# Attention loop of a macaron block: one of the gate's two projections, the gating and a row scale change places in their engines' queues

## The chip, the cores and the metric

The kernel runs on one core of one Trainium2 chip. The metric is the device time of one execution in microseconds. "Before" is the median of three timed runs; beside them one execution was taken by the hardware profiler, and all rows shown here are of that one.

## The reference

Eight sequences of 512 tokens with 256 channels, in fp32, go through three layers: half a feed-forward layer with four experts, an attention layer of the RWKV-6 kind, and the feed-forward layer again. Each has a layer norm before it and is added to its input. The attention layer is what the change is about:

```python
xx = shifted(x) - x
mix = tanh((x + xx * time_maa_x) @ time_maa_w1)            # five groups of 32
m = einsum('btsd,sdc->sbtc', mix, time_maa_w2)
xw, xk, xv, xr, xg = (x + xx * (time_maa_s + m[s]) for each s)
r, k, v, g = xr @ Wr, xk @ Wk, xv @ Wv, silu(xg @ Wg)
w = time_decay + tanh(xw @ time_decay_w1) @ time_decay_w2
y = wkv6(r, k, v, w, u)                                    # a scan over tokens, per head
out = (group_norm(y) * g) @ Wo
```

The scan is not run token by token. The products of r and k over blocks of 1, 2, 4, ... 64 tokens are made as bands of a matrix of weights, a level at a time; between two levels VectorE multiplies r and k with the decay over the block.

## The kernel before, in words

The three layers run one after the other. In the profiled execution the attention layer lies between about 390 and 888 us. It is one software pipeline over the eight sequences. Round `i` (`step(i, a, b, c)` in the program of each engine) does three things at once: part `a` prepares sequence i+1 (norm, mixes, projections), part `b` makes the levels and outputs of sequence i, and part `c` finishes sequence i-1 (group norm, gate, output projection, residual, and norm and router of the next feed-forward layer). Round -1 has only `a`, round 0 has no `c`, round 7 has no `a`, round 8 has only `c`; so rounds 1 to 6 are the full ones.

Each engine runs its own queue in the order in which its `step` is written, and waits where a semaphore is behind. TensorE's results go to eight banks of PSUM. The list `FILLS` (L812 to L819) names every result in the order in which TensorE makes it, and `Banks` (L824) deals the banks out in turn; `open` (L869) waits until whoever reads a bank's last content has emptied it. An order changed in `FILLS` thus also changes who shares a bank with whom.

What the change touches, in the order of a full round:

- Levels: `band` on TensorE makes the products of level m (L1454), `double(i, n)` on VectorE multiplies r and k for the next one (L1202; its second instruction also waits for the band before it), `keep_band` (L1230) copies a band under a mask into the weights and so empties its two banks.
- Mix products: `mixes` (L1400) makes eight results `m{s}{c}` (s is W, K, R or V, c the half of the channels) in the order of `ONE_EACH` (all four of c = 0, then of c = 1). VectorE's `mix` (L1235) reads them in the order of `MIXING` (W, K, R, V, both halves of each) and GpSimd's `add_x` (L1115) adds x, ten additions with those of G, and counts `xs_made`. G's products are `m4` (L1425) and `mix_gate` (L1242).
- g: TensorE's `project` of `g0` and `g1` (L1384, with Wg) for the two halves of the channels of sequence i, both after the mix products and ahead of band 8. ScalarE reads each twice (L1676, L1677).
- y: VectorE's statistics, then GpSimd's `group_normalise` (L1132, L1134, L1137), TensorE's transposes `yt` (L1377), ScalarE's copy with weight and bias (L1681), VectorE's gating `yt * gate` (L1329), and TensorE's output projection `o` (L1394, with Wo), which waits for the gating.
- z: VectorE adds `o` to the residual (L1338) and takes statistics (`z_var`); GpSimd's `row_scale` (L1123, L1125) makes scale and offset; ScalarE's `normalise` (L1633) makes `zn`; TensorE transposes it (`zt`) and GpSimd adds half of beta (L1147), after which SyncE stores the rows and loads the next residual.
- ScalarE's `scatter_pairs` (L1644 to L1646) places k and r of sequence i+1 for the levels.

## Time and profile before

| | |
|---|---|
| three timed runs | 1199.98, 1202.03 and 1203.83 us; median 1202.03 us |
| profiled execution, its own time | 1196.78 us |
| its span | 1195.1 us |
| busy over the span | PE 980.1 us (82%), VectorE 791.9 (66%), GpSimd 593.7 (50%), ScalarE 409.9 (34%) |
| granted TensorE clock, mean over the span | 0.922 of full speed |

The profile names the engines PE (TensorE's matmuls), PEld (its weight loads), DVE (VectorE), ACT (ScalarE), POOL (GpSimd) and SP (SyncE). A row of the timeline gives the start in us from the span's start, the duration in us, engine, line and instruction, how often it stands there (one row can join several in succession), and in square brackets how long the engine had been idle and what it had waited for. A fp32 matmul is recorded as two instructions. PEclk is the clock that was granted to TensorE, 1.00 being 2.4 GHz and 0.50 being 1.2 GHz.

### The profile page before, as it was taken

Reading aid. Unit: us, or ns where it says so; the run is one execution under the profiler, and the core shown is the slowest. Engines: PE = TensorE matmul, PEld = TensorE weight load, DVE = VectorE, ACT = ScalarE, POOL = GpSimd, SP = SyncE. Lnnn points to the kernel's source line nnn. Section 1 sums busy time; section 2 is a strip of 40 time slices with the busy share of each in tenths; the row PEclk is TensorE's granted clock in tenths of the full one; section 3 lists DMA queues with packets and bytes.
Section 4 is the critical chain, followed back from the end, with each engine's and each line's share of the span. In section 5 each row is a group of like instructions: output and inputs, shape, how many; then the busy total and the mean of one; then the engine's idle time right before and its main releaser. Section 6 shows DMA issues by size and latency. Waiting matters only on the chain. (4 is left out here: it accounts for less than half of the span.)

```text
span 1195.1 us, 23318 instructions
## 1 busy us (share of the span) xinstructions
PE 980.1 (82%) x7476; PEld 803.0 (67%) x7477; DVE 791.9 (66%) x1756; ACT 409.9 (34%) x748; POOL 593.7 (50%) x774
## 2 busy tenths in 40 slices
PE   4634799999991789898989999997432799999995
PEld 3634699999991357575757566675422699999994
DVE  6766477767772367778777785966339277777774
ACT  1130343443431145261625435341222234343431
POOL 5452466666663513617172734433318266666663
PEclk9999999999996689899989989998655699999997
DMA  7930111121200010020202011010134112121110
GB/s 244 379 121 0 50 56 57 51 64 51 65 28 22 18 36 19 1 73 1 72 0 70 35 35 52 2 55 1 54 112 177 36 50 64 52 64 48 59 43 11
DMA packets 45835, 72.53 MB, mean 61 GB/s; under 512 B 7437, under 2 KB 32461, under 8 KB 45776
## 3 DMA queue, kind: packets, MB, share of 16 engines
q1 hardware_dynamic: 28368, 38.19, 9.3%
q0 software_dynamic: 8960, 25.18, 6.9%
q10 hardware_dynamic: 8448, 8.39, 2.0%
q8 instruction: 35, 0.57, 0.2%
q14 instruction: 24, 0.20, 0.0%
HBM read 48.15 MB, written 25.95 MB: 62 GB/s over the span
## 5 line engine op out<-in xcount | busy, mean ns | idle before, releaser
L695 PE MATMUL ps_y<-wo_high,hidden_t_high 128*128 128x256 f32 x560 | 162.9, 291 | 5.2 <-DVE hidden_t_low L626 5.2
L695 PE MATMUL ps_y<-wo_high,hidden_t_low 128*128 128x256 f32 x560 | 157.0, 280 | 0.0
L695 PE MATMUL ps_y<-wo_low,hidden_t_high 128*128 128x256 f32 x560 | 156.9, 280 | 0.0
L1115 POOL TENSOR_TENSOR x_mixed<-x_mixed,xn_t 128x512 f32<-128x512 f32 x80 | 97.4, 1252 | 43.5 <-DVE x_mixed L1235 39.1
L695 PE MATMUL ps_h<-w_high,xn_t_high 128*128 x280 | 118.4, 423 | 0.4 <-issue 0.3
L1132 POOL TENSOR_TENSOR y_rstd<-y_var,minus_half 128x16 f32<-128x16 f32 x8 | 23.7, 2967 | 177.8 <-DVE y_var L1279 177.8
L695 PE MATMUL ps_h<-w_low,xn_t_high 128*128 x280 | 112.1, 400 | 0.0
L695 PE MATMUL ps_h<-w_high,xn_t_low 128*128 x280 | 111.8, 399 | 0.0
L695 PEld LDWEIGHTS ps_y<-wo_high,hidden_t_high 128*128 128x128 f32 x560 | 106.0, 189 | 6.2 <-issue 6.2
L762 ACT ACTIVATE xn_t_high<-ps_xt 128x256 fp32r<-128x256 f32 x70 | 27.0, 385 | 236.3 <-PE ps_xt L705 236.3
L777 ACT ACTIVATE hidden_t_high<-ps_ht 128x512 fp32r<-128x512 f32 x140 | 76.3, 595 | 91.2 <-PE ps_ht L727 91.2
L695 PEld LDWEIGHTS ps_y<-wo_low,hidden_t_high 128*128 128x128 f32 x560 | 106.1, 190 | 0.0
L695 PEld LDWEIGHTS ps_y<-wo_high,hidden_t_low 128*128 128x128 f32 x560 | 105.9, 189 | 0.0
L573 POOL TENSOR_TENSOR z_rstd<-z_var_eps,minus_half 128x1 f32<-128x1 f32 x70 | 51.1, 730 | 99.2 <-DVE z_var_eps L651 99.2
L769 ACT ACTIVATE stage<-stage 128x512 f32<-128x512 f32 x140 | 86.0, 632 | 31.5 <-DVE stage L639 31.4
L639 DVE TENSOR_TENSOR stage<-ps_h,b 128x512 f32<-128x512 f32 x140 | 89.8, 680 | 9.6 <-PE ps_h L695 9.6
L1202 DVE TENSOR_TENSOR RK<-RK,block_decay 128x1024 f32<-128x1024 f32 x48 | 63.1, 1314 | 43.3 <-PE banks L1454 26.1
L626 DVE TENSOR_TENSOR hidden_t_low<-ps_ht,hidden_t_high 128x512 fp32r<-128x512 f32 x140 | 89.9, 682 | 2.7 <-ACT hidden_t_high L777 2.7
L645 DVE TENSOR_TENSOR stage<-ps_y,stage 128x256 f32<-128x256 f32 x70 | 29.7, 425 | 89.9 <-PE ps_y L695 89.9
L431 PE MATMUL ps_index<-is_tile,is_row 128*128 128x35 f32 x128 | 28.0, 407 | 59.7 <-DVE is_row L474 59.7
L727 PE MATMUL ps_ht<-ident,stage 128*128 128x128 f32 x560 | 73.0, 273 | 2.2 <-ACT stage L769 2.2
L1454 PEld LDWEIGHTS banks<-RK 64*128 64x128 f32 x1024 | 61.0, 191 | 13.8 <-issue 13.1
(202 smaller groups left out, 2301.6 us busy)
## 6 DMA issues: line engine op xcount, KB each, us to landing
stage<-in_L_ffn_W SPq DMA_DIRECT2D x8, 1024.0 KB, 10.1
rows_after_attention<-row_out SPq DMA_DIRECT2D x8, 1024.0 KB, 4.3
x_in<-in_L_attn_x SPq DMA_DIRECT2D x8, 512.0 KB, 4.5
rows_of_x<-xn ACTq DMA_DIRECT2D x8, 512.0 KB, 6.4
rows_of_x<-x_in ACTq DMA_DIRECT2D x8, 512.0 KB, 9.9
b<-in_L_ffn_b SPq DMA_DIRECT2D x8, 512.0 KB, 11.1
x_in<-after_ffn SPq DMA_DIRECT2D x8, 512.0 KB, 3.9
row_out<-after_ffn SPq DMA_DIRECT2D x8, 512.0 KB, 4.0
```

The costliest lines, as they stand in the source:

```text
L431: m = nc.tensor.matmul(pi[:], is_row[:, t, :], is_tile[:, t, :], start=(t == 0), stop=(t == NT - 1))
L573: g.tensor_tensor(rs_z[p][:], ve_z[p][:], sh.lane[:, 0:1], ALU.pow).then_inc(s["z_rstd"], 1)
L626: v.tensor_tensor(ht_low[p][:, n * h:(n + 1) * h, :].rearrange("p k t -> p (k t)"), p_ht[:, n, :], ht_high[p][:, n * h:(n + 1) * h, :].rea ...
L639: v.tensor_tensor(hb[p][:, n * HB:(n + 1) * HB].unsqueeze(1), p_h[:, n, :].unsqueeze(1), sh.b1[:, ds(e), n * HB:(n + 1) * HB], ALU.add).th ...
L645: v.tensor_tensor(z[p], p_y[p][:, 0:C], xn_bo[p], ALU.add).then_inc(s["z_made"], 1)
L695: m = mm.matmul(out_, lhs, rhs, start=first and n == 0, stop=last and n == 3 * len(pairs) - 1)
L727: m = mm.transpose(p_ht[:, n, q * P:(q + 1) * P], hg[p][:, k * P:(k + 1) * P], sh.ident[:])
L769: nc.scalar.activation(hg[p][:, n * HB:(n + 1) * HB], hb[p][:, n * HB:(n + 1) * HB], ACT.Gelu).then_inc(s["h_made"], 1)
L777: nc.scalar.activation(ht_high[p][:, n * h:(n + 1) * h, :].rearrange("p k t -> p (k t)"), p_ht[:, n, :], ACT.Copy).then_inc(s["ht_high_mad ...
L1115: g.tensor_tensor(xs[i][:, c, :], xs[i][:, c, :], xt[:, c, 1:T + 1], ALU.add).then_inc(s["xs_made"], 1)
L1202: v.tensor_tensor(changed(rk), changed(rk if n else near), by_half.unsqueeze(3).to_broadcast([P, 2, blocks, m]), ALU.mult).then_inc(s["mul ...
L1454: i = mm.matmul(ps[:, hl, col:col + HALF].rearrange("p (b m) -> p b m", m=m), rk[r_, 1, hp, t_], rk[r_, 0, hp, t_].rearrange("p (b two m) ...
```

## The change

- TensorE: `g0` is projected between band 4 and the mix products; `g1` stays behind them. `FILLS` follows.
- VectorE: `mix` takes the eight products in the order in which TensorE makes them. The gating of sequence i-1 comes ahead of `keep_band(i, 8)`.
- GpSimd: the row scale of z comes after the sixth of the ten additions (behind W, K and R; V and G follow it), and the addition of half of beta stays behind all.
- ScalarE: the normalisation of z comes behind the scatter of k.

```diff
--- before.py
+++ after.py
@@ -811,8 +811,8 @@
 
 FILLS = [("b", "near0", 2), ("b", "near1", 2), ("a", "xt0", 1), ("a", "xt1", 1), ("b", "p2", 2)]
 FILLS += [("b", "v0", 1), ("b", "v1", 1), ("a", "mixa", 1), ("a", "mixb", 1), ("b", "p4", 2)]
-FILLS += [("a", f"m{s}{c}", 1) for s, c in ONE_EACH]
-FILLS += [("b", "g0", 1), ("b", "g1", 1), ("b", "p8", 2), ("c", "yt0", 1), ("c", "yt1", 1)]
+FILLS += [("b", "g0", 1)] + [("a", f"m{s}{c}", 1) for s, c in ONE_EACH]
+FILLS += [("b", "g1", 1), ("b", "p8", 2), ("c", "yt0", 1), ("c", "yt1", 1)]
 FILLS += [("a", "m4", 2), ("a", "d1", 1), ("c", "o0", 1), ("c", "o1", 1), ("b", "p16", 2)]
 FILLS += [("a", "k0", 1), ("a", "k1", 1), ("b", "p32", 2), ("a", "r0", 1), ("a", "r1", 1), ("c", "zt0", 1)]
 FILLS += [("c", "zt1", 1), ("b", "p64", 2), ("a", "d2", 2), ("b", "kt0", 1), ("b", "kt1", 1)]
@@ -1140,9 +1140,12 @@
                     if c:
                         group_normalise(i - 1)
                     if a:
-                        add_x(i + 1, MIXING + [(G_, c) for c in range(CC)])
+                        add_x(i + 1, MIXING[:6])
                     if c:
                         row_scale(1, "z_var", "z_rstd", "z_scale", "zn_made", i - 1)
+                    if a:
+                        add_x(i + 1, MIXING[6:] + [(G_, c) for c in range(CC)])
+                    if c:
                         upto(pool, "zn_made", i)
                         g.tensor_tensor(xr, xr, sh.half_beta[:].unsqueeze(1).to_broadcast([P, TB, C]), ALU.add
                                         ).then_inc(s["row_made"], 1)
@@ -1318,15 +1321,16 @@
                         keep_band(i, 4)
                     if a:
                         bk.filled(dve, "v1", i)
-                        mix(i + 1, MIXING)
+                        mix(i + 1, ONE_EACH)
                     if b:
                         double(i, 3)
-                        keep_band(i, 8)
                     if c:
                         dve.wait_ge(s["gate_made"], i)
                         bk.emptied(dve, "yt0", i - 1)
                         bk.emptied(dve, "yt1", i - 1)
                         v.tensor_tensor(yt[:], yt[:], gate[:], ALU.mult).then_inc(s["gated"], 1)
+                    if b:
+                        keep_band(i, 8)
                     if a:
                         bk.filled(dve, "g1", i)
                         mix_gate(i + 1)
@@ -1566,12 +1570,12 @@
                         by_columns("mixb", i + 1, slot, sh.mix1[:, :, G_ * LORA:(G_ + 1) * LORA], xxx)
                     if b:
                         band(i, 4)
+                        project("g0", i, sh.wm["Wg"], xs[G_], slice(0, P))
                     if a:
                         bk.emptied(pe, "mixa", i + 1)
                         mixes(i + 1)
                     if b:
-                        for k in range(CC):
-                            project(f"g{k}", i, sh.wm["Wg"], xs[G_], slice(k * P, (k + 1) * P))
+                        project("g1", i, sh.wm["Wg"], xs[G_], slice(P, 2 * P))
                         band(i, 8)
                     if c:
                         pe.wait_ge(s["yn_made"], i)
@@ -1683,13 +1687,13 @@
                     if a:
                         bk.filled(act, "d2", i)
                         ac(d1[:], bk.filled(act, "d1", i + 1)[:, 0:HALF_T], ACT.Tanh).then_inc(bk.e("d1"), 1)
-                    if c:
-                        normalise(1, xr, zn, "z_scale", "zt1", "zn_made", i - 1)
                     if a:
                         if b:
                             bk.filled(act, "near1", i)
                             act.wait_ge(s["multiplied"], LAST * i + 1)
                         scatter_pairs("k", i + 1, 1, 0)
+                    if c:
+                        normalise(1, xr, zn, "z_scale", "zt1", "zn_made", i - 1)
                     if b:
                         bk.emptied(act, "p16", i)
                         ps = bk.filled(act, "p32", i)
```

## Rows read from the trace of the kernel before

**Rows 1.** Two of the six full rounds; columns as the profile's windows have them

```profile
core 0: us, PE busy (x) PEld busy (x) DVE busy (x) ACT busy (x) POOL busy (x), PEclk, DMA share, GB/s
...
583.60:640.60 57.00, 53.16 (x497) 37.14 (x495) 42.15 (x98) 23.34 (x46) 25.13 (x18) 0.94 0.11 37
...
640.60:693.80 53.20, 49.77 (x497) 35.35 (x494) 41.72 (x98) 23.32 (x46) 25.08 (x18) 1.00 0.12 39
```

**Rows 2.** TensorE's timeline: the start of the first and of the eighth sequence's round

```profile
471.61 2.01 PE L1440 MATMUL banks<-RK_near 64*128 64x128 f32 x32
...
803.02 2.01 PE L1440 MATMUL banks<-RK_near 64*128 64x128 f32 x32
```

**Rows 3.** Timeline (start us, us, engine, line, instruction), 640 to 667: band 4 to gating

```profile
651.83 2.00 PE L1454 MATMUL banks<-RK 64*128 64x64 f32 x32
...
653.76 1.99 PE L1400 MATMUL banks<-mix_a,mix_w 32*128 32x512 f32 x12
...
655.79 1.21 DVE L1230 COPY_PREDICATED weights<-mask,banks 128x1024 f32<-128x1024 uint8 x1
...
656.92 5.35 DVE L1235 SCALAR_TENSOR_TENSOR x_mixed<-banks,maa,shift_less_x 128x512 f32<-128x512 f32 x8
...
657.15 1.22 PE L1400 MATMUL banks<-mix_a,mix_w 32*128 32x512 f32 x4 [1.40 <-DVE weights L1230]
...
658.29 3.70 PE L1384 MATMUL banks<-x_mixed,Wg 128*128 128x512 f32 x8
...
659.42 1.90 POOL L1137 TENSOR_TENSOR yn<-yn,y_rstd 128x1024 f32<-128x1024 f32 x1
...
661.93 2.00 PE L1454 MATMUL banks<-RK 64*128 64x64 f32 x32
...
664.00 1.55 DVE L1202 TENSOR_TENSOR RK<-RK,block_decay 128x1024 f32<-128x1024 f32 x1 [1.55 <-PE banks L1454]
...
664.55 1.45 ACT L1681 ACTIVATE yn_t<-banks,vectors 128x512 f32<-128x512 f32 x2 [1.43 <-PE banks L1377]
...
665.54 1.26 DVE L1230 COPY_PREDICATED weights<-mask,banks 128x1024 f32<-128x1024 uint8 x1
```

**Rows 4.** The same timeline, 667 to 694: gating to the last level

```profile
666.70 1.93 DVE L1329 TENSOR_TENSOR yn_t<-yn_t,gate 128x1024 f32<-128x1024 f32 x1
...
668.77 3.71 PE L1394 MATMUL banks<-Wo,yn_t 128*128 128x256 f32 x16 [1.74 <-DVE yn_t L1329]
...
675.32 0.16 DVE L1174 TENSOR_SCALAR var_eps<-mean_var 128x4 f32<-128x4 f32 x1
...
675.56 2.07 POOL L1123 TENSOR_TENSOR rstd<-var_eps,minus_half 128x4 f32<-128x4 f32 x1 [1.78 <-DVE var_eps L1174]
...
678.05 2.08 ACT L1633 ACTIVATE row_out<-row_out,offset,rstd 128x256 f32<-128x256 f32 x4 [10.59 <-POOL offset L1125]
...
679.11 1.22 DVE L1202 TENSOR_TENSOR RK<-RK,block_decay 128x1024 f32<-128x1024 f32 x1
...
680.20 2.36 POOL L1147 TENSOR_TENSOR row_out<-row_out,half_beta 128x1024 f32<-128x1024 f32 x1 [2.29 <-ACT row_out L1633]
...
684.95 1.22 DVE L1202 TENSOR_TENSOR RK<-RK,block_decay 128x1024 f32<-128x1024 f32 x1 [2.22 <-PE banks L1472]
```

**Rows 5.** Timeline, 560 to 625: the round before, at a lower clock

```profile
601.32 5.40 PE L1384 MATMUL banks<-x_mixed,Wg 128*128 128x512 f32 x8
...
608.72 1.95 DVE L1202 TENSOR_TENSOR RK<-RK,block_decay 128x1024 f32<-128x1024 f32 x1 [3.25 <-PE banks L1454]
...
613.89 5.40 PE L1394 MATMUL banks<-Wo,yn_t 128*128 128x256 f32 x16 [2.14 <-DVE yn_t L1329]
```

**Rows 6.** Windows of two microseconds inside that round

```profile
602.00:604.00 2.00, 2.00 (x4) 0.68 (x3) 2.00 (x4) 0.00 (x0) 1.86 (x2) 0.50 0.00 0
```

**Rows 7.** All waits of the attention stage: TensorE's mix products on VectorE

```profile
PE banks L1400 <- DVE weights L1230: 8.8, 7, 1.4
```

**Rows 8.** The page's part 5: GpSimd's additions of x

```profile
L1115 POOL TENSOR_TENSOR x_mixed<-x_mixed,xn_t 128x512 f32<-128x512 f32 x80 | 97.4, 1252 | 43.5 <-DVE x_mixed L1235 39.1
```

## The prediction, made before the changed kernel was run

> **What bounds the kernel now.** I read first the windows, one for each round of the attention loop. A full round takes 53.2 us at a full clock and up to 57.0 us where the granted clock falls to 0.94 [rows 1]; I call the two a clean and a dirty round. The six full rounds together take 803.02 - 471.61 = 331.4 us, 55.2 us each [rows 2]. In both rows of the windows TensorE is busy for all but 3.4 to 3.8 us of its round, and VectorE for all but 11 to 15 us. So TensorE looks like the bound, but its few idle microseconds do not lie just anywhere.
>
> Then I followed one clean round in the timeline from band 4 on. Band 4 ends at 653.83, six mix products follow, and then TensorE stands for 1.40 us, since the seventh needs the banks of band 4, which VectorE empties at 657.00 [rows 3]. This wait is there in seven rounds, 8.8 us in all [rows 7]. Meanwhile VectorE is the late one: it starts its eight mix products at 656.92 and has them done at 662.27. Now the roles change: g's projection (3.70 us) and band 8 still stand in TensorE's queue, band 8 ends at 663.93, and VectorE waits 1.55 us for it at its next doubling [rows 3]. Behind that stand keep_band 8 (1.26 us) and the gating (1.93 us), and TensorE, out of work, waits 1.74 us for the gating before it projects `o` at 668.77 [rows 3, 4]. So the path from 656.9 to 668.8 is: mix products on VectorE, g and band 8 on TensorE, doubling, copy and gating on VectorE. From `o` to the end of the round, 693.76 - 668.77 = 25.0 us (the next round begins at 640.58 + 53.2), TensorE is the bound and has no idle time worth naming.
>
> The dirty round (583.6 to 640.6) shows what the two idle spells of TensorE go with. After the first the granted clock is 0.50, the 1.2 GHz level [rows 6], and Wg's eight instructions take 5.40 us against 3.70; after a wait of 2.14 us for the gating, `o` takes 5.40 us against 3.71 [rows 3 to 5]. By the timeline, Wg is slow in four of the six full rounds and `o` in two.
>
> **The change, part by part.** Times below are those of the clean round.
>
> Half of g ahead of the mix products. TensorE's `g0` costs 3.70 / 2 = 1.85 us [rows 3] and needs nothing of this round but a bank that was emptied long before: 653.83 to 655.7. The mix products then run to 657.9 or 658.9: at most 1.99 + 1.22 = 3.2 us [rows 3], less if the last two, which now stand apart because of the wait, overlap with others as the first six do. The first is there at about 656.1, before VectorE is free at 656.92: 0.8 us of slack. Their place among the banks moves by one; the bank of the sixth is now emptied by VectorE at 657.00 and that of the last one by ScalarE's two reads of `g0`, about 1.2 us behind it, at 656.9. Both are in time within 0.3 us, so the 1.40 us wait goes. `g1` takes 1.85 us and needs only VectorE's first mix product; band 8 (2.00 us) needs the second and third. Band 8 ends between 661.75 and 662.75, against 663.93.
>
> The order of `mix`. Eight instructions of 5.35 / 8 = 0.67 us before and after, free by itself. What it does is to empty the banks that `g1` and band 8 take after one and three of them, not three and seven. The price is that W's second half is made fifth, not second: GpSimd begins its additions only when the group norm ends, 659.42 + 1.90 = 661.32 [rows 3], when all but one are made, so nobody waits. In round -1, which has no group norm, GpSimd loses some 2 us for that, but TensorE's d1 stands behind `m4` there, so I take nothing for it.
>
> Gating ahead of the copy of level 8. VectorE is ready for the doubling at 664.00 - 1.55 = 662.45, and band 8 now lets it start there or up to 0.4 us later. The doubling took 1.55 us here and 1.95 us in the round before [rows 3, 5]; since it now runs wholly beside GpSimd's additions I take 1.95: it ends at 664.4 to 664.85. The gate's other input, ScalarE's copy of `yt`, ends 666.00 - 663.93 = 2.07 us behind band 8 [rows 3], at 663.8 to 664.8, just in time; its source, the group norm, is ready at 661.32, just in time too. The gating takes 1.93 us and `o` starts 0.14 us behind it [rows 4]: 666.5 to 666.9, I take 666.7, which is 2.1 us earlier than 668.77. keep_band 8 (1.26 us) falls into VectorE's wait for `o` instead. The second half of `o` goes to the bank that it empties, 1.4 us after `o` starts and before the first half is done (1.86 us): 0.4 us of slack, and nothing if that is gone but a bit of `o`.
>
> The row scale among the additions. GpSimd ends its sixth addition, at 1252 ns each [rows 8], at 661.32 + 7.5 = 668.8 and then waits for `z_var`, which comes 6.71 us behind the start of `o` (675.32 + 0.16 - 668.77) [rows 4]: an idle spell of 4.6 us that was work before. The scale is made in the same 2.3 us as now, so it comes no earlier against `o`. Behind it are four additions, 5.0 us, then the addition of half of beta (2.36 us), then the scale of x. Counted from `o`, the additions end at 9.1 + 5.0 = 14.1 us and the beta row at 16.5, against 13.8 now (680.20 + 2.36 - 668.77) [rows 4]. Who waits: V's projection in the next round, 25 + 5 us behind `o`; the norm of x, some 21 us behind; SyncE's store of the rows and its next load, 2.7 us later, with most of a round in hand. So I cost it at nothing, and 2.7 us of slack is what is used up.
>
> The normalisation of z behind the scatter of k. K's projection ends about 9.3 us behind `o` (Wr starts at 10.2), and a scatter takes some 2 us, half of it before that end; `zn` then needs 2.08 us [rows 4] and is there at 12.5, and TensorE wants it when r is done at 13.9. Nothing.
>
> What GpSimd's later additions stand beside is new: the gate's product and doubling 5 (1.22 us at 679.11) [rows 4] ran alone and now run beside them. The rows have the same doubling at 1.95 us beside additions [rows 5], so each may take 0.7 us more. VectorE waits 2.22 us for TensorE before doubling 6 [rows 4], so I take nothing here, and as the other end the 0.7 us of one doubling a round. The Trainium skill (GPSIMD Engine Reference, Specifications) says that GpSimd's SBUF interfaces are shared with VectorE and contend with instructions of two SBUF inputs; by that the change moves additions from beside mix products, which read PSUM, to beside products with two SBUF inputs, a cost the diff alone doesn't show. Here 1.22 against 1.95 us [rows 4, 5] agrees with it; taken to the end, two such instructions a round on the path, it would make 1179.5 to 1188.3.
>
> **The sum.** A round is 666.7 - 640.58 = 26.1 us to `o` and 25.0 us behind it: 51.1 us. Of the clock's losses I take those of Wg as gone, since the idle spell before it goes, and keep those of `o` in two rounds (2 x 1.69 = 3.4 us), since TensorE still waits 1.5 us or so for the gating. Six rounds: 6 x 51.1 + 3.4 = 310.0 us against 331.4, or -21.4. Round 0 loses its own wait for the banks of band 4 (8.8 - 6 x 1.4 = 0.4 us), and in round -1 `m4` stands behind seven mix products, not eight (0.7 us): -1.1. Rounds 7 and 8 have no part `a`, and their gating waits for the group norm: nothing. In all -22.5 us: 1196.8 us, the profiled execution's own time, becomes 1174.3. That execution was 5.2 us below the median of the timed runs, so on their scale 1202.0 becomes **1179.5 us**. Something under 0.3%, 3.6 us, can't be told from no change.
>
> **The rivals.**
>
> The clock's losses stay (chance 0.14). For it: `o` has fallen to the lower clock after waits that I forecast still; in a denser loop the fall may just land on another instruction. Against: in the clean rounds a wait of 1.4 us didn't cost it. Then the round gains 2.1 us only: 12.6 + 1.1 = 13.7 us, 1188.3 us.
>
> GpSimd's additions get in the way (0.10). As said, one doubling a round 0.7 us longer on the path, most likely doubling 6, if the beta row slips beside it: 4.4 us of the gain back, 1183.9 us.
>
> The move doesn't bring band 8 forward (0.10). The wait for a bank would only change its place: the last mix product now wants ScalarE to have read `g0`. Band 8 would end at 663.9, and only the copy of 1.26 us would be off the path: 7.6 us, and with half of what Wg loses by the clock (7.3 us over four rounds) some 11 us, 1191 us.
>
> Slower (0.03). `g0` now stands ahead of the mix products, on which VectorE, the late engine, feeds. If TensorE is at the 1.2 GHz level there, 1.85 us become 3.7, and `g0`, mixes, `g1` and band 8, 8.9 us together, become 17.8: `o` would start 9 us later than I say, and with 25.0 and 1.7 us behind it a round is 61.7 us, 1202 + 6 x 6.5 = 1241 us. It decides from the point at which a round loses 55.2 - 51.1 + 0.6 = 4.7 us to it, more than half of that stretch at the low clock. Against: the clean round has a full clock throughout [rows 1], and in the dirty one the fall comes behind the idle spell, not ahead of it.
>
> **How the numbers follow.** The forecast has 0.60, the three rivals below the old time 0.34 together, slower 0.03, and 0.03 are left for gains and losses that cancel. Low end: no clock loss at all and the early end of `o` (666.5): 6 x 50.9 = 305.4, a gain of 26.0 + 1.1 = 27.1 us, which gives 1169.7 from the profiled execution and 1174.9 from the median; I take 1171 us. High end: the clock's losses stay and additions cost 4.4 us: 1192.7, rounded to 1193. Faster by over 0.3%: 0.60 and 0.34 less 0.02 for cases of it that end short: 0.92. Within: 0.05. Slower: 0.03.
>
> **What would show it.** The waits list should have the mix products' wait for VectorE's copy (8.8 us) gone or under 2 us. In a full round TensorE should run Wg's first half right behind band 4 and `o` should start 26 us into the round. VectorE's wait before its doubling at level 8 (1.55 to 3.25 us) should be under 0.5 us. The gating should follow that doubling directly, and GpSimd should show six additions, a wait of 4 to 5 us, the scale, and four additions. The windows should have rounds of 51 to 53 us, and no 0.50 in the first half of a round. Wrong would be: a round over 54 us; Wg's second half behind a wait of a microsecond; a doubling 6 of 1.9 us with the key transposes late behind it; or a long wait of VectorE for `yt`.

## The result, and the profile after

The changed kernel took 1190.86 us in the median of 13 runs (1184.91 to 1204.37), the kernel before 1201.84 us in 13 (1190.21 to 1204.58). The ratio is 0.9928 with a 95% interval of 0.990 to 0.9956: faster by 0.7%, 8.7 us, where 22.5 us were forecast. (The two medians as they stand lie 11.0 us apart, a ratio of 0.991, which is inside that interval.) The profiled execution of the changed kernel was its fastest, 1184.91 us; against the one of before (1196.78 us) it is 11.9 us shorter, against a forecast of 1174.3.

The page of the changed kernel:

```profile
PE 972.6 (82%) x7476; PEld 803.3 (68%) x7477; DVE 815.3 (69%) x1756; ACT 410.9 (35%) x748; POOL 611.9 (52%) x774
...
L1115 POOL TENSOR_TENSOR x_mixed<-x_mixed,xn_t 128x512 f32<-128x512 f32 x80 | 111.1, 1420 | 39.7 <-DVE x_mixed L1238 39.7
```

VectorE is busy 23 us longer than before (815.3 against 791.9 us) with the same 1756 instructions, and one of GpSimd's additions takes 1420 ns against 1252 [rows 8]. Nothing was added to either engine, so something makes the same instructions longer. That is the first thing to notice.

The starts of the seventh and eighth sequence's rounds (TensorE's timeline of the changed kernel, lines moved by up to four from those of before):

```profile
734.82 2.01 PE L1444 MATMUL banks<-RK_near 64*128 64x128 f32 x32
...
786.30 2.01 PE L1444 MATMUL banks<-RK_near 64*128 64x128 f32 x32
```

From the start of round 1 at 472.30 to that of round 7 at 786.30, the six full rounds take 314.0 us, against 331.4 before [rows 2] and 310.0 forecast. (The first line of rows 2, at 471.61, is the start of round 1 and so of the second sequence, not of the first; the 331.4 us are right.) The first five have 52.4 to 52.6 us each, the last 51.5.

A round up to the output projection, in the order of time (changed kernel, the round that begins at 577.20):

```profile
590.38 1.98 PE L1388 MATMUL banks<-x_mixed,Wg 128*128 128x512 f32 x4
...
592.29 2.94 PE L1404 MATMUL banks<-mix_a,mix_w 32*128 32x512 f32 x16
...
593.57 5.33 DVE L1238 SCALAR_TENSOR_TENSOR x_mixed<-banks,maa,shift_less_x 128x512 f32<-128x512 f32 x8
...
595.17 1.98 PE L1388 MATMUL banks<-x_mixed,Wg 128*128 128x512 f32 x4
...
597.08 2.00 PE L1458 MATMUL banks<-RK 64*128 64x64 f32 x32
...
599.15 1.96 DVE L1205 TENSOR_TENSOR RK<-RK,block_decay 128x1024 f32<-128x1024 f32 x1
...
601.19 1.97 DVE L1331 TENSOR_TENSOR yn_t<-yn_t,gate 128x1024 f32<-128x1024 f32 x1
...
603.14 1.25 DVE L1233 COPY_PREDICATED weights<-mask,banks 128x1024 f32<-128x1024 uint8 x1
...
603.28 3.71 PE L1398 MATMUL banks<-Wo,yn_t 128*128 128x256 f32 x16 [1.10 <-DVE yn_t L1331]
```

This half is the forecast almost to the tenth. Wg's first half runs right behind band 4, the mix products (2.94 us) have no wait in them, band 8 ends at 599.08, VectorE's doubling begins at once, the gating follows it, and `o` starts 603.28 - 577.20 = 26.08 us into the round; I had said 26.1. Before it was 28.2 in the clean round. keep_band 8 lies under `o`, as meant. In the list of waits the mix products' wait [rows 7] is gone, and three others matter (changed kernel; us in total, times, longest):

```profile
PE banks L1489 <- DVE RK L1205: 11.9, 8, 1.7
...
PE banks L1398 <- DVE yn_t L1331: 10.0, 7, 2.2
...
DVE RK L1205 <- PE banks L1458: 7.5, 3, 5.7
```

VectorE's wait for bands is down from 26.1 us to 7.5. But the first line is new in its size: TensorE waits 11.9 us for the last doubling ahead of the key transposes, where it was 3.4. Here is the same round behind `o` (changed kernel):

```profile
612.38 6.29 POOL L1115 TENSOR_TENSOR x_mixed<-x_mixed,xn_t 128x512 f32<-128x512 f32 x4
612.41 2.14 DVE L1353 SCALAR_TENSOR_TENSOR gate<-g_tanh,g_half 128x1024 f32<-128x1024 f32 x1
...
614.47 1.06 DVE L1198 TENSOR_TENSOR block_decay<-block_decay 128x16 f32<-128x16 f32 x1
...
618.63 2.35 POOL L1150 TENSOR_TENSOR row_out<-row_out,half_beta 128x1024 f32<-128x1024 f32 x1
618.68 2.32 DVE L1198 TENSOR_TENSOR block_decay<-block_decay 128x8 f32<-128x8 f32 x1
...
620.92 1.21 DVE L1205 TENSOR_TENSOR RK<-RK,block_decay 128x1024 f32<-128x1024 f32 x1
...
622.19 0.88 PE L1489 MATMUL banks<-ident,RK 128*128 128x128 f32 x6 [1.74 <-DVE RK L1205]
```

GpSimd's addition of half of beta starts at 618.63. VectorE's next instruction is the product of totals of level 6, 128 x 8 elements, 0.15 us of work. It begins at 618.68 and ends at 621.00, with the addition. The doubling behind it starts at 620.92 and the key transposes wait 1.74 us. A tiny product of totals at 614.47 (1.06 us for 128 x 16, 0.17 before) and the gate's product (2.14 us against 1.21) stand in the same way beside GpSimd's additions of x. From `o` to the end of the round it is 26.45 us in place of 25.0. The kernel before, at the same places:

```profile
677.88 1.21 DVE L1349 SCALAR_TENSOR_TENSOR gate<-g_tanh,g_half 128x1024 f32<-128x1024 f32 x1
...
682.57 0.15 DVE L1195 TENSOR_TENSOR block_decay<-block_decay 128x8 f32<-128x8 f32 x1
```

Counted from `o`, the product of totals of level 6 begins at 13.8 us there (682.57 - 668.77) and at 15.4 in the changed kernel (618.68 - 603.28). The two holds ahead of it, 0.9 us each, have pushed it back, and it now comes 0.05 us behind the start of half of beta. Of the 2.22 us that VectorE waited for TensorE [rows 4] 1.6 are used up by then; the third hold, 2.17 us over the product's own 0.15, finds only 0.6 us left, and some 1.5 stick out. With 0.05 us between them it can also go the other way: in the last full round the product goes first and the doubling behind it meets half of beta (2.56 us), and in the second profile below that is so in five rounds of six. The price is the same, since in either case the doubling ends some 1.1 us behind half of beta.

The new wait costs 1.45 us by itself. What the lower clock costs in the stage behind it is seen in round 7, where nothing of the order changed on TensorE. Changed kernel, then kernel before:

```profile
829.31 1.54 PE L1489 MATMUL banks<-ident,RK 128*128 128x128 f32 x6 [1.35 <-DVE RK L1205]
...
831.79 3.68 PE L1521 MATMUL banks<-v,weights 128*128 128x64 f32 x16
```

```profile
845.09 0.88 PE L1485 MATMUL banks<-ident,RK 128*128 128x128 f32 x6 [1.35 <-DVE RK L1202]
...
846.47 2.00 PE L1517 MATMUL banks<-v,weights 128*128 128x64 f32 x16
```

Behind a wait of 1.35 us for the same doubling, which both have, the outputs take 3.68 us in the one and 2.00 in the other: the granted clock is 0.50 in the one and 1.00 in the other. The wait is not what brought the lower clock here: in the changed kernel's windows of 2 us the clock is at 0.50 from about 822 us on, ahead of the wait, and the key transposes are slow too (1.54 against 0.88 us). Six of the thirteen profiles have this slow stretch in round 7, in kernels with GpSimd's move (both profiles of the changed kernel, e6) and without it (e3, e4, e8); so it is not shown to come from the change.

For the profiled execution the books are: 17.4 us gained in the six full rounds; round 1 begins 0.7 us later, where 1.1 us earlier was forecast; and from the start of round 7 to the end of the span it takes 396.8 us against 392.1, 4.7 us lost. That leaves 12.0 us, so more than half of what this execution fell short lies outside the full rounds. Up to round 8's first transposes round 7 costs 7.4 us, of which later stages give some back. The late start goes with 1.7 us at K's projection in round 0 (5.37 against 3.67 us), at the lower clock, behind two waits of 0.67 and 0.62 us that the kernel before hasn't got there; whether the change brought that fall is open.

### The profile page after: what moved, and what is told of

The parts are those of the page before. It is cut to its first block and busy times, and to the rows that moved or that the text cites. A ratio compares the mean times of both kernels' runs of the same rounds, so it can differ in the third digit from the quotient of the medians.

```text
span 1183.1 us, 23314 instructions
## 1 busy us (share of the span) xinstructions
PE 972.6 (82%) x7476; PEld 803.3 (68%) x7477; DVE 815.3 (69%) x1756; ACT 410.9 (35%) x748; POOL 611.9 (52%) x774
## 5 line engine op out<-in xcount | busy, mean ns | idle before, releaser
L1115 POOL TENSOR_TENSOR x_mixed<-x_mixed,xn_t 128x512 f32<-128x512 f32 x80 | 111.1, 1420 | 39.7 <-DVE x_mixed L1238 39.7
L431 PE MATMUL ps_index<-is_tile,is_row 128*128 128x35 f32 x128 | 27.9, 407 | 59.9 <-DVE is_row L474 59.9
L1205 DVE TENSOR_TENSOR RK<-RK,block_decay 128x1024 f32<-128x1024 f32 x48 | 66.1, 1377 | 13.9 <-PE banks L1458 7.5
```

The costliest lines, as they stand in the source:

```text
L431: m = nc.tensor.matmul(pi[:], is_row[:, t, :], is_tile[:, t, :], start=(t == 0), stop=(t == NT - 1))
L1115: g.tensor_tensor(xs[i][:, c, :], xs[i][:, c, :], xt[:, c, 1:T + 1], ALU.add).then_inc(s["xs_made"], 1)
L1205: v.tensor_tensor(changed(rk), changed(rk if n else near), by_half.unsqueeze(3).to_broadcast([P, 2, blocks, m]), ALU.mult).then_inc(s["mul ...
```

## The experiments

All times are medians, with the ratio to the kernel before measured in the same session on the same chip (before: 1196.1, 1197.0 and 1196.6 us in the three sessions, 1201.8 for the line of the first profile). The ratio is an estimate from all those runs, so it can differ a little from that of the medians. "Full rounds" is the time from the start of round 1 to that of round 7 in the profile; "to o" and "behind o" are the parts of a full round, in the middle four of the six.

| kernel | time, us | ratio (95%) | full rounds | to o | behind o |
|---|---|---|---|---|---|
| before | 1196.1 to 1197.0 | 1 | 331.4 | 28.2 to 31.4 | 25.0, 26.7 |
| changed, first profile | 1190.9 | 0.9928 (0.990 to 0.9956) | 314.0 | 26.1 | 26.45 |
| a1 changed, again | 1189.4 | 0.9946 (0.9911 to 0.9981) | 328.2 | 26.1 to 28.4 | 26.45 to 32.0 |
| e1 beta last | 1173.9 | 0.981 (0.9768 to 0.9852) | 308.6 | 26.1 | 25.0 |
| e2 GpSimd's old order | 1168.8 | 0.9789 (0.9743 to 0.9834) | 305.7 | 26.1 | 25.0 |
| e5 g and gating alone | 1173.7 | 0.9808 (0.9762 to 0.9855) | 306.2 | 26.1 | 25.0 |
| e6 beta in four | 1172.8 | 0.9797 (0.9773 to 0.9822) | 307.4 | 26.1 | 25.4, 25.6 |
| e7 GpSimd and ScalarE alone | 1195.9 | 1.0008 (0.9979 to 1.0036) | 327.3 | 28.2 | 26.45 |
| e3 g alone | 1184.8 | 0.9899 (0.9879 to 0.9919) | 315.7 | 27.1 | 25.0, 26.7 |
| e4 gating alone | 1189.9 | 0.9931 (0.9907 to 0.9955) | 322.7 | 27.1, 29.2 | 25.0 |
| e8 collision alone | 1174.0 | 0.981 (0.9783 to 0.9837) | 307.6 | 26.1 | 25.3 |
| e9 old order, beta in four | 1168.8 | 0.9759 (0.9734 to 0.9784) | 305.2 | 26.1 | 25.0 |
| e10 is e2 once more | 1170.9 | 0.9796 (0.9763 to 0.983) | 305.7 | 26.1 | 25.0 |

**First session: where the missing gain is.** The changed kernel once more:

> The changed kernel once more, as the measure for the three beside it. By every theory a full round has 26.1 us up to the output projection and 26.45 us behind it where the clock is full, 52.5 us, and the time is about 1191 us. If the lower clock is a matter of the single execution, this profile will have its losses in other places than the first one, which had none in the six full rounds and about 7 us in round 7.

The time came again, the profile did not: three of its six full rounds are 57.4, 59.4 and 54.8 us long. The reason stands behind the key transposes (second profile of the changed kernel, then a window of two microseconds in it):

```profile
675.12 2.34 POOL L1150 TENSOR_TENSOR row_out<-row_out,half_beta 128x1024 f32<-128x1024 f32 x1
...
675.83 2.71 DVE L1205 TENSOR_TENSOR RK<-RK,block_decay 128x1024 f32<-128x1024 f32 x1 [0.66 <-PE banks L1476]
...
678.60 0.87 PE L1489 MATMUL banks<-ident,RK 128*128 128x128 f32 x6 [1.78 <-DVE RK L1205]
...
680.19 3.68 PE L1521 MATMUL banks<-v,weights 128*128 128x64 f32 x16
```

```profile
core 0: us, PE busy (x) PEld busy (x) DVE busy (x) ACT busy (x) POOL busy (x), PEclk, DMA share, GB/s
...
680.00:682.00 2.00, 2.00 (x17) 1.81 (x9) 0.00 (x0) 1.83 (x5) 0.00 (x0) 0.50 0.69 252
```

In this profile the product of totals meets the last addition of x in five of the six full rounds (1.06 us), and it is the doubling that stands beside half of beta: 2.71 us in place of 1.22. TensorE waits 1.78 us for it, and then runs at 0.50 of its clock, the 1.2 GHz level, from about 680 to 697. The outputs take 3.68 us, not 2.00. The same happens from 621 to 635. Each of the two falls begins in the stage behind the key transposes and reaches into the next round, up to `o`. Together they cost 14.1 us (328.2 against 314.0): the first 6.2 us (4.9 in its round, 1.3 in the next up to `o`), the second 7.8 (5.5 and 2.3). So the wait costs 1.45 us where the clock stays, and 6 to 8 us more where a fall follows, as it does twice here.

e1 moves the addition of half of beta behind the row scale of x:

```diff
                         add_x(i + 1, MIXING[6:] + [(G_, c) for c in range(CC)])
+                    if has_next(i):
+                        row_scale(0, "x_var", "x_rstd", "x_scale", "xn_made", i + 2)
                     if c:
                         upto(pool, "zn_made", i)
                         g.tensor_tensor(xr, xr, sh.half_beta[:].unsqueeze(1).to_broadcast([P, TB, C]), ALU.add
                                         ).then_inc(s["row_made"], 1)
-                    if has_next(i):
-                        row_scale(0, "x_var", "x_rstd", "x_scale", "xn_made", i + 2)
```

> The changed kernel, but GpSimd adds half of beta behind the row scale of x, as its last work of the round. Theory A (a two-input product of VectorE stands until GpSimd's running addition has ended; the addition of half of beta, 2.35 us, now meets the product of totals of level 6): that product falls from 2.32 us to about 0.15, the part behind the output projection falls from 26.45 to about 25.0 us, a round to 51.1, and the time by 6 x 1.45 = 8.7 us to about 1182. Theory B (the part is longer because GpSimd and ScalarE are late as such): GpSimd has the same work, so 52.5 us a round and 1191 us. Theory C (the missing gain is all in the clock): no change, 1191 us.

```profile
665.81 1.06 DVE L1198 TENSOR_TENSOR block_decay<-block_decay 128x8 f32<-128x8 f32 x1
...
667.51 1.23 DVE L1205 TENSOR_TENSOR RK<-RK,block_decay 128x1024 f32<-128x1024 f32 x1 [0.64 <-PE banks L1476]
...
667.90 0.89 POOL L1125 TENSOR_TENSOR offset<-minus_mean,rstd 128x4 f32<-128x4 f32 x1
...
668.75 2.35 POOL L1152 TENSOR_TENSOR row_out<-row_out,half_beta 128x1024 f32<-128x1024 f32 x1
```

The product of totals now meets the last addition of x and is held for 1.06 us, not 2.32; I had said 0.15, which was wrong. It is early enough: the doubling at 667.51 waits for TensorE, not the other way round, and ends before the addition begins at 668.75. In the four middle rounds there are 25.0 us behind `o` and 51.1 in all, and none of the full ones has a fall of the clock. In the last of them there is no row scale of x in between, half of beta comes right behind the additions, and now it is the doubling that meets it: 2.57 us for 1.2 us of work, a wait of 1.64 us ahead of the key transposes, 26.4 us behind `o`. The time fell by 15.5 us, more than the 8.7 expected. I put the rest down to the falls of the clock, which cost a1's full rounds 14 us and these none; that is read from one profile of each. GpSimd adds half of beta even later than in the changed kernel, so its lateness as such (theory B) is out.

e2 puts GpSimd's ten additions together again and keeps all else:

```diff
                     if a:
-                        add_x(i + 1, MIXING[:6])
+                        add_x(i + 1, MIXING + [(G_, c) for c in range(CC)])
                     if c:
                         row_scale(1, "z_var", "z_rstd", "z_scale", "zn_made", i - 1)
-                    if a:
-                        add_x(i + 1, MIXING[6:] + [(G_, c) for c in range(CC)])
-                    if c:
                         upto(pool, "zn_made", i)
```

> The changed kernel with GpSimd's order as before: ten additions, then the row scale of z, then half of beta. Theory A: half of beta ends about 15 us behind the output projection, ahead of the product of totals of level 6, so 25.0 to 25.3 us there, rounds of 51.1 to 51.5 us and about 1183 us. The row scale is made about 1 us later than in the changed kernel and has that in hand, since ScalarE takes it behind the scatter of k. Theory B: a row scale behind ten additions is late, and the round stays at 52.5 us or grows; 1191 us or more. Theory C: 1191 us.

```profile
659.35 2.36 POOL L1147 TENSOR_TENSOR row_out<-row_out,half_beta 128x1024 f32<-128x1024 f32 x1 [2.78 <-ACT row_out L1634]
...
661.72 0.16 DVE L1195 TENSOR_TENSOR block_decay<-block_decay 128x8 f32<-128x8 f32 x1
...
663.16 1.22 DVE L1202 TENSOR_TENSOR RK<-RK,block_decay 128x1024 f32<-128x1024 f32 x1 [1.29 <-PE banks L1473]
...
664.44 0.87 PE L1486 MATMUL banks<-ident,RK 128*128 128x128 f32 x6 [0.29 <-DVE RK L1202]
```

The addition ends at 661.71 and the product of totals goes at 661.72 in 0.16 us. The middle four full rounds are 51.07 to 51.09 us, and none of the six has a fall of the clock; my forecast for a round was 51.1. The time is 20.7 us under that of the changed kernel beside it: one move of the four had taken away most of what the others bring.

e5 also gives ScalarE its old order, so that of the change only Wg's first half, the mix order and the gating are left (the diff ahead of the prediction without its GpSimd and ScalarE parts).

> The kernel before with only two of the four moves: half of g's projection with the order of the mixes, and the gating ahead of the copy of level 8. GpSimd's and ScalarE's orders stay. Theory A: 26.1 us up to the output projection as in the changed kernel, and behind it 25.0 us plus what a row scale some 1 us late costs with ScalarE waiting for it ahead of the scatter of k (scatter done by about 13.5 us against 10.6, the first copy of level 32 late): 25.0 to 26.5 us, so 1182 to 1190 us. Theory B: worse than the changed kernel, over 1191 us. Theory C: 1191 us.

Rounds of 51.07 to 51.09 us again, and 1173.7 us, whose interval overlaps with e2's. Where the normalisation of z stands on ScalarE is worth nothing that can be told. The times that I had expected from theory A (about 1182 us for e1, 1183 for e2, 1182 to 1190 for e5) were all too high, by 8 to 14 us: they gave back only the hold of 1.45 us a round and left the changed kernel's losses at the lower clock where they were.

**Second session: the parts, and the kind of hold.** e6 cuts the addition of half of beta into four:

```diff
-                        g.tensor_tensor(xr, xr, sh.half_beta[:].unsqueeze(1).to_broadcast([P, TB, C]), ALU.add
-                                        ).then_inc(s["row_made"], 1)
+                        for t in range(TB):
+                            ins = g.tensor_tensor(xr[:, t, :], xr[:, t, :], sh.half_beta[:], ALU.add)
+                        ins.then_inc(s["row_made"], 1)
```

> The changed kernel with the addition of half of beta cut into four instructions of 128x256, the same work on GpSimd at the same place in its queue. Theory A1 (VectorE's instruction stands until the GpSimd instruction that is running has ended, and then goes): the product of totals of level 6 is held for at most one quarter, about 0.6 us, not 2.32; the doubling behind it meets the other quarters and takes up to 1.9 us; the part behind the output projection is 25.0 to 25.8 us against 26.45, a round 51.1 to 51.9 us, 1178 to 1186 us on the scale where the changed kernel has 1190. Theory A2 (it stands until GpSimd's queue has no work left, or both go at half rate): the product stays above 1.5 us and the round at 52.5 us; no change against the changed kernel.

```profile
613.47 3.76 POOL L1151 TENSOR_TENSOR row_out<-row_out,half_beta 128x256 f32<-128x256 f32 x4
613.52 0.69 DVE L1199 TENSOR_TENSOR block_decay<-block_decay 128x8 f32<-128x8 f32 x1
...
614.31 1.65 DVE L1206 TENSOR_TENSOR RK<-RK,block_decay 128x1024 f32<-128x1024 f32 x1
...
616.02 0.87 PE L1490 MATMUL banks<-ident,RK 128*128 128x128 f32 x6 [0.71 <-DVE RK L1206]
```

The whole is 3.76 us long, 1.4 us longer than in one piece, and yet the product of totals is held for only 0.69 us and the key transposes wait 0.71 us in place of 1.74. (So in three full rounds; in the other three it is the doubling that meets the quarters, 1.75 to 1.78 us, and the wait is 0.82 to 0.85.) So VectorE gets in when an instruction of GpSimd's ends, not when its queue is empty (A1, not A2). It is a hold no longer than one instruction. Of the forecast, 51.5 us a round is inside its range, but 1172.8 us lies 5 us below its low end of 1178, as for e1, e2 and e5. More work on GpSimd, in smaller pieces, made the kernel some 17 us faster than the changed one (ratios 0.9797 and 0.9946, each to its own session).

e7 is the kernel before with only the GpSimd and ScalarE moves.

> The kernel before with only GpSimd's row scale among the additions and ScalarE's normalisation behind the scatter of k; TensorE's and VectorE's orders are those of before. Theory A: these moves gain nothing and cost what half of beta or an addition beside VectorE's products costs, up to 1.45 us a round behind the output projection (26.45 us at a full clock) and nothing ahead of it (28.2 us): rounds of 54.6 us where the clock is full, the time 0 to 10 us over that of before. Rival: the moves are harmless by themselves and hurt only in the denser loop: 53.2 us where the clock is full and no change in time.

```profile
625.12 2.34 POOL L1150 TENSOR_TENSOR row_out<-row_out,half_beta 128x1024 f32<-128x1024 f32 x1
625.16 2.32 DVE L1198 TENSOR_TENSOR block_decay<-block_decay 128x8 f32<-128x8 f32 x1
...
628.67 0.87 PE L1488 MATMUL banks<-ident,RK 128*128 128x128 f32 x6 [1.73 <-DVE RK L1205]
```

The same hold of 2.32 us on the product of totals in three of the full rounds, one of 2.68 to 2.72 us on the doubling in the other three, a wait of 1.73 to 1.78 us ahead of the key transposes in all, 26.4 to 26.5 us behind `o` in every full round, 27.9 to 28.2 ahead of it: 54.4 to 54.7 us a round, as theory A had it. The time is that of before within the interval. In its profile no full round fell to the lower clock, though the wait ahead of the mix products was there (8.8 us in seven times) and so were those ahead of `o` and of the key transposes. So such a wait doesn't bring a fall each time.

e3 has only Wg's first half and the order of the mixes, e4 only the gating ahead of the copy (each is its part of the diff).

> The kernel before with only the first half of g's projection ahead of the mix products and VectorE's order of the mixes. Theory A: TensorE's wait of 1.4 us ahead of the seventh mix product goes, band 8 ends where VectorE is ready, but the copy of level 8 still stands ahead of the gating: 26.1 + 1.2 = 27.3 us up to the output projection and 25.0 behind it, 52.3 us a round, with Wg's losses at the lower clock gone: about 7 to 15 us under before.

> The kernel before with only the gating ahead of the copy of level 8. TensorE's wait ahead of the seventh mix product stays, the output projection starts 1.2 us earlier, at 27.0 us in a round with a full clock: 52.0 us there. The losses at the lower clock that follow that wait stay, so about 7 us under before; if the lower clock followed the wait for the gating more than the wait ahead of the mix products, up to 12 us.

TensorE's timeline of e3, then of e4:

```profile
591.13 1.98 PE L1384 MATMUL banks<-x_mixed,Wg 128*128 128x512 f32 x4
...
600.29 5.40 PE L1394 MATMUL banks<-Wo,yn_t 128*128 128x256 f32 x16 [2.15 <-DVE yn_t L1329]
```

```profile
596.68 1.22 PE L1401 MATMUL banks<-mix_a,mix_w 32*128 32x512 f32 x4 [1.40 <-DVE weights L1230]
597.82 5.40 PE L1385 MATMUL banks<-x_mixed,Wg 128*128 128x512 f32 x8
...
609.34 3.72 PE L1395 MATMUL banks<-Wo,yn_t 128*128 128x256 f32 x16 [1.09 <-DVE yn_t L1328]
```

They split the two clock losses. With `g0` ahead, Wg is never slow, but `o` waits 2.11 to 2.15 us in four of the six full rounds and is slow in three of these. With the gating ahead, `o` waits at most 1.09 us and is never slow, but Wg, behind the wait of 1.20 to 1.41 us, is slow in five of six. With both (e5) neither is. The effects on the time add up: 1.0% and 0.7%, together 1.7% against 1.9% measured for e5. Both times are as forecast, 12.1 and 7.1 us under before.

**Third session: the collision alone.** e8 is e2 with one more addition on GpSimd that nobody needs, into a tile of its own:

```diff
                                         ).then_inc(s["row_made"], 1)
+                        each = sh.half_beta[:].unsqueeze(1).to_broadcast([P, TB, C])
+                        g.tensor_tensor(spare[:], each, each, ALU.add)
```

> The variant with GpSimd's order of before, and one more addition of 128x1024 on GpSimd right behind that of half of beta, into a tile that nobody reads: the collision alone, with every row scale and addition that matters where it was. It starts about 14.7 us behind the output projection, where the product of totals of level 6 stands (0.15 us now). Theory A: that product is held for 2 us or more, the part behind the output projection grows from 25.0 by 0.8 to 1.5 us, TensorE waits over 1 us for the key transposes, and in some rounds the granted clock falls to 0.50 behind that wait as in the second profile of the changed kernel: 1174 to 1190 us against 1169. Theory B (it was the late row scale or the late addition as such): unchanged, 51.1 us a round and 1169 us.

```profile
663.76 1.89 POOL L1151 TENSOR_TENSOR spare<-half_beta 128x1024 f32<-128x1024 f32 x1
...
663.81 1.86 DVE L1198 TENSOR_TENSOR block_decay<-block_decay 128x8 f32<-128x8 f32 x1
...
666.87 0.88 PE L1489 MATMUL banks<-ident,RK 128*128 128x128 f32 x6 [0.63 <-DVE RK L1205]
```

It starts 0.05 us ahead of the product of totals, which then takes 1.86 us in place of 0.16. Nothing else moved: no row scale of z, no addition of x. The part behind `o` grows by 0.33 us only, less than the 0.8 I gave as the low end, because GpSimd's instruction is 1.89 us long here, and VectorE waits for TensorE at that place anyway (1.29 us in e2); some 0.3 us stick out. The clock didn't fall in a full round, and the wait ahead of the key transposes is 0.63 us, not over 1. 1174.0 against 1170.9 us beside it has the forecast's direction, but the two intervals overlap, so the time alone shows nothing. The hold is shown, and in this run its price is what exceeds the cover.

> The variant with GpSimd's order of before, and the addition of half of beta in four instructions. In the full rounds nothing changes, 51.1 us: there the addition runs beside statistics. In rounds 6 and 7, which have no statistics of x, the product of totals of level 6 is held for 0.6 us and not 2.2: 1 to 2 us less in all, and up to 5 us if the clock's fall in round 7 goes with it. A miss of theory A would be no shorter product in rounds 6 and 7.

In round 7 the product of totals takes 0.58 us and not 2.21, as A1 has it; in round 6 it took only 0.17 in e2 already and takes 0.57 here, which I had wrong. In the full rounds, also contrary to what I wrote, the longer addition (2.8 us in all) now reaches it in four of the six (0.7 us), still under the cover. 1168.8 us is the same as 1170.9 by the intervals. It is the lowest ratio measured, 0.9759.

> The variant with GpSimd's order of before once more, as the measure for the two beside it and to see whether its rounds of 51.1 us at a full clock come again: by theory A they do, since TensorE has no wait over 1.2 us in a full round, and the time is 1165 to 1176 us. If the full clock was luck, some rounds are 3 to 8 us longer, as in the second profile of the changed kernel.

The full rounds came again to 0.01 us: 305.7 us in both, no fall of the clock. The version that beats both kernels is therefore the change without GpSimd's part: 0.979 and 0.980, against 0.9928 and 0.9946 for the whole change.

## Why the prediction was wrong, and where it was right

The step that failed is the one on what GpSimd's later additions stand beside. It said that each product beside them may take 0.7 us more, that "VectorE waits 2.22 us for TensorE before doubling 6 [rows 4], so I take nothing here", and gave 0.7 us a round as the other end. The runs show in its place 1.45 us a round, 8.7 us for six. Half of beta, which stood beside statistics before, now holds up either the product of totals of 0.15 us (2.32 us), which the sum didn't have, or the doubling 6 behind it (2.56 to 2.72 us against 1.22), which the sum took as covered; either way TensorE waits 1.6 to 1.8 us for that doubling (e7: the same from GpSimd's and ScalarE's moves alone; e1, e2, e6: gone or cut when the addition is elsewhere or in pieces; e8: made at will). That is the second rival, which I gave 0.10 and half the price. Two errors are in that step. I priced contention by an average, 1.95 over 1.22 us, when its kind is a hold as long as the other engine's current instruction. And the wait of 2.22 us was no cover. It stands ahead of the doubling, so it hides nothing of a hold on the doubling itself; and all that VectorE does ahead of it draws on it: in the changed kernel the gate's product and the product of totals of level 5, held 0.9 us each, leave 0.6 us of it for the hold of 2.17. The prediction's own times came close: half of beta from 14.1 to 16.5 us behind `o`, the product of level 6 at 13.8 and the doubling at 16.2 (684.95 - 668.77) as before. The trace of before had a row that shows the hold, and I didn't read it: in round 6, where no statistics of x stand in between, half of beta and that product met already. Kernel before:

```profile
789.34 2.47 POOL L1147 TENSOR_TENSOR row_out<-row_out,half_beta 128x1024 f32<-128x1024 f32 x1 [2.19 <-ACT row_out L1633]
...
789.63 2.21 DVE L1195 TENSOR_TENSOR block_decay<-block_decay 128x8 f32<-128x8 f32 x1
```

The clock was the second term. The first rival, at 0.14, said that "the fall may just land on another instruction", but priced it as if the falls stayed where they were. What happened in the second profile is that rival joined with the second one: twice the clock fell behind the new wait of 1.8 us ahead of the key transposes, which cost 6.2 and 7.8 us (a1). In the first profile no full round fell, in the second two falls lengthened three of them. The timed runs lie in a similar spread: mean granted clocks over the span of 0.911 to 0.927 in the 25 runs of the changed kernel, and of 0.922 to 0.933 in the 12 of e2 and e10. So the clock's share of the median is argued, not measured: the hold is 8.7 us in each profile, the falls 14.1 us in one and nothing in the other. And part of what the first profile fell short is chance as far as is known: the 4.7 us from round 7 on.

Point by point:

- Half of g ahead: right. The wait went, band 8 came early, Wg at the lower clock went with it (e3, e4).
- The order of the mixes: right, also in its price (some 2 us were forecast): in round -1 GpSimd waits 1.54 us once, and `m4` starts a mix product earlier.
- Gating ahead of the copy: right to 0.1 us (26.08 against 26.1).
- The row scale among the additions: the idle spell was forecast at 4.6 us and is 3.9; that nobody waits for GpSimd's results was right. Its last four additions took 6.29 us, not 5.0, so that half of beta starts 15.35 us behind `o`, not 14.1. The cost came through VectorE, not through a result.
- The normalisation behind the scatter: nothing, right (e2 and e5).
- The sum: 310.0 us for six full rounds against 314.0 in the profile. With GpSimd's part taken out it is 305.7, 4.3 better than forecast: 3.4 since `o` lost nothing to the clock, where I had kept that much, and 0.8 since the first and the last full round are shorter than 51.1 us.
- The Trainium skill's rule (GPSIMD Engine Reference, Specifications), that GpSimd's SBUF interfaces are shared with VectorE and contend with instructions of two SBUF inputs, was the right warning; the traces agree with it (2.32 us against 0.15 for a product of two SBUF inputs), and they show a hold. I gave it no place in the sum, and half its size in the rival: 0.7 us a round against 1.45.
- Slower: its mechanism didn't appear. TensorE was at a full clock for `g0`.

What stays open: which of the waits leads to a fall of the clock in a given execution. In the full rounds, waits of up to 1.22 us ahead of `o` were followed by none; 1.2 to 1.4 us ahead of Wg, 1.75 ahead of the key transposes and 2.1 ahead of `o` by falls in some executions and rounds and not in others (e7: three waits of 1.2 to 1.8 us in each round, no fall). In round 0 the clock fell behind waits of 0.67 and 0.62 us. So the length of the wait ahead doesn't settle it.

## What to carry to other kernels

When work is moved on GpSimd, ask what VectorE does in the same microseconds, not only who waits for the result: a VectorE instruction of 0.15 us stood here as long as GpSimd's current instruction (2.32 us), so put GpSimd's long additions beside VectorE's copies from PSUM and statistics, or cut them. A cover ("it waits for TensorE anyway") counts only for what stands ahead of the wait, and there for the sum of all delays; it hides nothing of a delay to the instruction behind it. And take the parts of a bundled change apart once it is measured: here the moves on TensorE and VectorE were worth 2%, and with GpSimd's among them under 1% was left.

## What the runs showed of the hardware that I had not expected

- A product of 128 x 8 elements on VectorE (0.15 us by itself) took 2.32 us beside one GpSimd addition of 2.35 us, 1.06 us beside one of 1.2 us, 0.69 us beside one of a quarter the size, and 1.86 us beside an addition whose result nobody uses. A hold by instruction. It goes the other way too: in e1 a step of GpSimd's that takes 0.20 us elsewhere (L1125) took 0.89 us beside a doubling of VectorE's that had begun 0.4 us before it, and both ended at 668.8.
- The statistics and copies from PSUM beside the same additions kept their times (1.40 and 1.25 us).
- The small steps ahead of the row scale are held too: in e2 a step of 0.17 us on 128 x 4 elements (`minus_mean`, one SBUF input) took 0.90 us beside half of beta, and ended with it. So it isn't only products of two inputs.
- The granted clock stayed at 1.00 through the six full rounds in the profiles of e1, e2, e5, e6, e8, e9 and e10, and also in those of e7 and of the changed kernel's first; in its second it fell twice, for some 14 and 17 us, behind waits of about 1.8 us that the first one had too.
